# The last pair of a conditioned residual kernel: rows regrouped, sixteen channels computed a second time, and the store split over two issuing engines

## The diff under test

Only the last pair is treated differently. Its output goes to a tile of its own, `last`, and is so ordered that the DRAM rows of 16 KB `k, r, h, e` (row 64k + 16r + 8h + e of the pair) lie in SBUF as `k, h, e, r`: four partitions in a row belong to one `e`. ScalarE writes the last map's columns in that order with four activations in place of one, and two more fill `both_away`. The store of 2 MB is split: ScalarE issues two parts with `e` 0 to 3 of the first batch row; GpSimd issues two parts with `e` 5 to 7 of it and two with all of the second batch row. The 8 rows of 16 KB with `e` = 4 of the first batch row (16 channels) aren't stored from `last`: TensorE computes those 16 channels a second time with eight matmuls, VectorE and ScalarE evict one half each to `spare`, and GpSimd stores them as two transfers of 16 pieces of 4 KB. Before its parts GpSimd also issues small DMAs from `row` to tiles that nothing reads, `aside` (5 rows, one per half) and `aside8` (8 rows, one per away transfer). GpSimd thus issues ten DMAs, of which nine come behind the wait for the evicted last pair.

```diff
@@ -35,6 +35,11 @@
     x_pairs = x.rearrange("(q k) (i u) t -> q (k i) (u t)", k=2, u=2)
     out_pairs = out.rearrange("(q k) (i u) t -> q (k i) (u t)", k=2, u=2)
 
+
+    AWAY = 4
+    last_rows = out_pairs[PAIRS - 1, :, :].rearrange("(k r h e) f -> k h e r f", k=2, r=4, h=2)
+    away_rows = out[B - 2, :, :].rearrange("(m e u) t -> e m u t", e=8, u=2)[AWAY, :, :, :]
+
     ctx = ExitStack()
     with ctx:
         def sb(name, shape, dt=fp32):
@@ -55,12 +60,21 @@
         bias_sb = sb("bias_sb", [C, S1])
         biasT = sb("biasT", [S1, 2, HC])
         bias_of = sb("bias_of", [C, B])
+        biasT_last = sb("biasT_last", [S1, C])
+        biasT_away = sb("biasT_away", [S1, 16])
+        bias_last = sb("bias_last", [C, 2])
+        bias_away = sb("bias_away", [16, 2])
+        last = sb("last", [C, 2 * T])
+        spare = sb("spare", [C, T])
+        aside = sb("aside", [5, 2, 32], int32)
+        aside8 = sb("aside8", [8, 2, 32], int32)
         ident = sb("ident", [C, C])
 
...
+        both_away = sb("both_away", [HC, 2, 16])
...
@@ -138,6 +164,24 @@
                 added = nc.gpsimd.tensor_tensor(map1[:, q % 2, k, :, :], w1_v[:, bass.ds(i1[b % GROUP], 1), :, :], ident_v, ALU.add)
                 if k == 1:
                     added.then_inc(maps_ready[q % SLOTS], 1)
+            for h in range(2):
+
+                nc.gpsimd.dma_start(aside[:, :, h * 16:(h + 1) * 16],
+                                    row[0:5, 0:64].rearrange("p (a b) -> p a b", a=2)[:, :, 0:16]).then_inc(aside_filled[h], LOAD)
+                if h == 0:
+                    pool.wait_ge(hi_out[SLOTS - 1], 2 * TURNS)
+                at = 32 * h
+                nc.gpsimd.dma_start(last_rows[0, h, AWAY + 1:8, :, :],
+                                    last[at + 4 * AWAY + 4:at + 32, :]).then_inc(mid_stored[h], LOAD)
+                nc.gpsimd.dma_start(last_rows[1, h, :, :, :],
+                                    last[HC + at:HC + at + 32, :]).then_inc(high_stored[h], LOAD)
+            for a in range(2):
+
+                nc.gpsimd.dma_start(aside8[:, :, a * 16:(a + 1) * 16],
+                                    row[0:8, 0:64].rearrange("p (a b) -> p a b", a=2)[:, :, 0:16]).then_inc(aside8_filled[a], LOAD)
+                pool.wait_ge(away_out[a], 1)
+                nc.gpsimd.dma_start(away_rows[:, :, a * HALF:(a + 1) * HALF],
+                                    spare[a * HC:a * HC + 16, a * HALF:(a + 1) * HALF]).then_inc(away_stored[a], LOAD)
 
         @block.tensor
         def _(pe):
@@ -148,6 +192,8 @@
             pe.wait_ge(onehot_ready, 1)
             pe.wait_ge(biasT_ready, 1)
             nc.tensor.matmul(acc1[:, 0:B], biasT[:, :, :], onehot[:, :], start=True, stop=True).then_inc(picked, 1)
+            nc.tensor.matmul(acc0[:, CHUNK:CHUNK + 2], biasT_last[:, :], onehot[:, B - 2:B], start=True, stop=True).then_inc(picked_last, 1)
+            nc.tensor.matmul(acc1[0:16, CHUNK:CHUNK + 2], biasT_away[:, :], onehot[:, B - 2:B], start=True, stop=True).then_inc(picked_away, 1)
 
             def combine(slot):
 
@@ -205,6 +251,8 @@
                     pair(s, twos, twos_before if s == 0 else twos, after if wraps else now, loads, begins and s == 0, ends and wraps)
 
             pe.wait_ge(bias_ready, 1)
+            pe.wait_ge(bias_last_ready, 1)
+            pe.wait_ge(bias_away_ready, 1)
             pe.wait_ge(maps_ready[0], 1)
             combine(0)
             group(2, 0, 2, 1, LOAD, True, False)
@@ -212,29 +260,52 @@
                 group(now * 2, now * 2 - 2, now + 1, now, now * LOAD, False, False)
             group(2 * TURNS, 2 * TURNS - 2, TURNS + 1, TURNS, TURNS * LOAD, False, True)
 
+            pe.wait_ge(lo_out[SLOTS - 1], 2 * TURNS)
+            for j in range(T // CHUNK):
+                acc, at = (acc0, acc1)[j // 2], j % 2 * CHUNK
+                for u in range(2):
+                    away = nc.tensor.matmul(acc[0:16, at:at + CHUNK], both_away[:, u, :],
+                                            xt[0:HC, SLOTS - 1, u * T + j * CHUNK:u * T + (j + 1) * CHUNK],
+                                            start=u == 0, stop=u == 1)
+                if j % 2 == 1:
+                    away.then_inc(away_done[j // 2], 1)
+
         @block.vector
         def _(dve):
             dve.wait_ge(row_ready, 1)
             dve.wait_ge(rep_loaded, LOAD)
             nc.vector.tensor_tensor(onehot[:, :], cond_rep[:, :], row[:, :], ALU.is_equal).then_inc(onehot_ready, 1)
             dve.wait_ge(turned, 1)
-            nc.vector.tensor_copy(biasT[:, :, :], acc0[0:S1, 0:C].rearrange("s (i u) -> s u i", u=2)).then_inc(biasT_ready, 1)
+            nc.vector.tensor_copy(biasT[:, :, :], acc0[0:S1, 0:C].rearrange("s (i u) -> s u i", u=2))
+            nc.vector.tensor_copy(biasT_last[:, :].rearrange("c (u s r) -> c u r s", u=2, r=4),
+                                  acc0[0:S1, 0:C].rearrange("c (r s u) -> c u r s", u=2, r=4))
+            nc.vector.tensor_copy(biasT_away[:, :].rearrange("c (m u) -> c m u", u=2),
+                                  acc0[0:S1, 0:C].rearrange("c (m e u) -> c e m u", e=8, u=2)[:, AWAY, :, :]).then_inc(biasT_ready, 1)
             dve.wait_ge(picked, 1)
             nc.vector.tensor_copy(bias_of[:, :], acc1[:, 0:B]).then_inc(bias_ready, 1)
+            dve.wait_ge(picked_last, 1)
+            nc.vector.tensor_copy(bias_last[:, :], acc0[:, CHUNK:CHUNK + 2]).then_inc(bias_last_ready, 1)
+            dve.wait_ge(picked_away, 1)
+            nc.vector.tensor_copy(bias_away[:, :], acc1[0:16, CHUNK:CHUNK + 2]).then_inc(bias_away_ready, 1)
             dve.wait_ge(bias_ready, 1)
 
-            def even_out(q, a):
-
-                nc.vector.tensor_scalar(xt[0:HC, q % SLOTS, a:a + HALF], acc0[0:HC, a:a + HALF],
-                                        bias_of[0:HC, 2 * q:2 * q + 1], None, ALU.add)
-                return nc.vector.tensor_scalar(xt[0:HC, q % SLOTS, T + a:T + a + HALF], acc0[HC:C, a:a + HALF],
-                                               bias_of[HC:C, 2 * q:2 * q + 1], None, ALU.add)
+            def even_out(to, bias, a):
+
+                nc.vector.tensor_scalar(to[0:HC, a:a + HALF], acc0[0:HC, a:a + HALF], bias[0:HC, :], None, ALU.add)
+                return nc.vector.tensor_scalar(to[0:HC, T + a:T + a + HALF], acc0[HC:C, a:a + HALF], bias[HC:C, :], None, ALU.add)
 
             for q in range(PAIRS):
+                to, bias = xt[:, q % SLOTS, :], bias_of[:, 2 * q:2 * q + 1]
+                if q == PAIRS - 1:
+                    dve.wait_ge(bias_last_ready, 1)
+                    to, bias = last[:, :], bias_last[:, 0:1]
                 dve.wait_ge(lo_done0, q + 1)
-                even_out(q, 0).then_inc(lo_out[q % SLOTS], 1)
+                even_out(to, bias, 0).then_inc(lo_out[q % SLOTS], 1)
                 dve.wait_ge(hi_done0, q + 1)
-                even_out(q, HALF).then_inc(hi_out[q % SLOTS], 1)
+                even_out(to, bias, HALF).then_inc(hi_out[q % SLOTS], 1)
+            dve.wait_ge(bias_away_ready, 1)
+            dve.wait_ge(away_done[0], 1)
+            nc.vector.tensor_scalar(spare[0:16, 0:HALF], acc0[0:16, 0:HALF], bias_away[:, 0:1], None, ALU.add).then_inc(away_out[0], 1)
 
         @block.scalar
         def _(act):
@@ -246,27 +317,57 @@
             def copy_maps(q):
 
                 act.wait_ge(combined, q + 1)
+                if q == PAIRS - 1:
+                    crossed = acc1[:, CB:T].rearrange("p (u k c) -> p u k c", u=2, k=2)
+                    for k in range(2):
+                        for u in range(2):
+                            nc.scalar.activation(
+                                both[k * HC:(k + 1) * HC, 1, u, k, :].rearrange("p (v s r) -> p v r s", v=2, r=4),
+                                crossed[k * HC:(k + 1) * HC, u, k, :].rearrange("p (v r s) -> p v r s", v=2, r=4), ACT.Identity)
+                    for u in range(2):
+                        copied = nc.scalar.activation(
+                            both_away[:, u, :].rearrange("p (m v) -> p v m", v=2),
+                            crossed[0:HC, u, 0, :].rearrange("p (v m e) -> p e v m", v=2, e=8)[:, AWAY, :, :], ACT.Identity)
+                    copied.then_inc(both_ready[q % SLOTS], 1)
+                    return
                 nc.scalar.activation(both[:, q % 2, :, :, :], acc1[:, CB:T], ACT.Identity).then_inc(both_ready[q % SLOTS], 1)
 
-            def odd_out(q, v, a):
-
-                return nc.scalar.activation(xt[HC:C, q % SLOTS, v * T + a:v * T + a + HALF], acc1[v * HC:(v + 1) * HC, a:a + HALF],
-                                            ACT.Identity, bias=bias_of[v * HC:(v + 1) * HC, 2 * q + 1:2 * q + 2])
+            def odd_out(to, bias, v, a):
+                return nc.scalar.activation(to[HC:C, v * T + a:v * T + a + HALF], acc1[v * HC:(v + 1) * HC, a:a + HALF],
+                                            ACT.Identity, bias=bias[v * HC:(v + 1) * HC, :])
 
             copy_maps(0)
             for q in range(PAIRS):
```

(42 more changed lines are left out.)

## The computation

```python
def _L0_cond_ref(x, weights, condition):      # weights (16, 128, 128)
    return jnp.einsum('bct,bcd->bdt', x, weights[condition])

def _L1_cond_ref(x, subjects, weights, biases):   # (32, 128, 128), (32, 1, 128)
    out = jnp.einsum('bct,bcd->bdt', x, weights[subjects])
    return out + jnp.transpose(biases[subjects], (0, 2, 1))

x = x + _L0_cond_ref(x, L0_cond_weights, itok_B_0_15)
x = x + _L1_cond_ref(x, itok_B_0_31, L1_cond_weights, L1_cond_biases)
```

## The kernel as it stood

| | |
|---|---|
| median of 3 runs | 642.19 us (642.09 to 642.31) |
| profiled execution | 642.1 us, span 640.3 us |
| busy share of the span | PE 84%, DVE 51%, ACT 50%, POOL 19% |
| DMA engines, mean busy share | 0.9 or more in 39 of 40 slices, 0.6 in the last |
| moved | 271.81 MB, 425 GB/s over the span |
| last store | issued at 623.96 us |

### Its profile

One profiled execution on the slowest core, in us unless ns is written; L12 is line 12 of the kernel. 1 busy time (PEld: TensorE's weight loads), 2 busy tenths in 40 slices (PEclk: granted clock), 3 DMA queues, 4 the chain that ended last, 5 costly groups with the idle time before them and its releaser, 6 DMA issues.

```text
span 640.3 us, 5935 instructions
## 1 busy us (share of the span) xinstructions
PE 538.1 (84%) x2308; PEld 234.1 (37%) x2308; DVE 329.2 (51%) x259; ACT 323.1 (50%) x321; POOL 124.0 (19%) x263
## 2 busy tenths in 40 slices
PE   1899999999889888898898888988988988889870
PEld 0344444444334333333343333333433433334330
DVE  0266666666455455545554555455445544554460
ACT  0466666666455455544554555455445545554450
POOL 2222222222122121221221211212212112122000
PEclk9999999999999999999999999999999999999995
DMA  9999999999999999999999999999999999999996
GB/s 362 434 404 430 431 429 430 432 428 432 434 427 432 433 428 432 433 428 432 432 430 430 433 431 430 430 432 430 431 432 430 429 433 430 430 433 430 429 431 272
DMA packets 18930, 271.81 MB, mean 425 GB/s; under 512 B 2241, under 2 KB 2274, under 8 KB 2274
## 3 DMA queue, kind: packets, MB, share of 16 engines
q1 hardware_dynamic: 9504, 137.37, 50.4%
q10 hardware_dynamic: 9410, 134.26, 49.0%
HBM read 137.40 MB, written 134.22 MB: 424 GB/s over the span
## 4 chain that ended last, share of the span: by engine, by line
DMA 65%; PE 29%; DVE 3%; POOLq 0%; ACT 0%; issue 0%; DVEq 0%; POOL 0%; SPq 0%; ACTq 0%
DMA out_dram<-xt 38%; DMA xt<-in_x_dram 25%; PE acc L160 25%; PE acc L155 4%; DMA w_sb<-in_w_dram 1%; DVE xt L228 1%; DVE xt L230 1%; DVEq L39 0%; ACT L249 0%; POOLq L127 0%; POOLq L130 0%; POOL map0T L137 0%; ACT both L249 0%; POOL map L138 0%; SPq L105 0%
## 5 line engine op out<-in xcount | busy, mean ns | idle before, releaser
L160 PE MATMUL acc<-xt,both 64*128 64x512 f32 x2048 | 472.2, 603 | 69.4 <-DMA xt<-in_x_dram 67.3
L253 ACT ACTIVATE xt<-acc,bias_of 64x1024 f32<-64x1024 f32 x256 | 283.6, 1108 | 282.4 <-PE acc L160 280.1
L228 DVE TENSOR_SCALAR xt<-acc,bias_of 64x1024 f32<-64x1024 f32 x128 | 163.3, 1276 | 279.1 <-PE acc L160 279.1
L160 PEld LDWEIGHTS acc<-xt,both 64*128 64x128 f32 x2048 | 189.6, 187 | 320.7 <-issue 210.8
L230 DVE TENSOR_SCALAR xt<-acc,bias_of 64x1024 f32<-64x1024 f32 x128 | 165.0, 1289 | 1.9
L137 POOL TENSOR_TENSOR map0T<-w0T_sb,ident 128x128 f32<-128x128 f32 x128 | 65.5, 512 | 467.0 <-PE acc L155 455.3
L155 PE MATMUL acc<-map,map0T 128*128 128x256 f32 x256 | 73.3, 409 | 1.0 <-POOL map L138 1.0
L138 POOL TENSOR_TENSOR map<-w_sb,ident 128x128 f32<-128x128 f32 x128 | 65.4, 511 | 0.0
L155 PEld LDWEIGHTS acc<-map,map0T 128*128 128x128 f32 x256 | 43.8, 191 | 52.4 <-issue 36.4
L249 ACT ACTIVATE both<-acc 128x512 f32<-128x512 f32 x64 | 38.2, 597 | 0.7
L249 ACT ACT_TABLE_LOAD x1 | 1.3, 1283 | 17.4 <-PE acc L155 17.4
(11 more groups left out here) (3 smaller groups left out, 0.3 us busy)
## 6 DMA issues: line engine op xcount, KB each, us to landing
xt<-in_x_dram SPq DMA_DIRECT2D x64, 2048.0 KB, 27.0
out_dram<-xt ACTq DMA_DIRECT2D x64, 2048.0 KB, 40.4
w_sb<-in_w_dram SPq DMA_DIRECT2D x1, 2048.0 KB, 9.4
w0T_sb<-in_w0T_dram SPq DMA_DIRECT2D x1, 1024.0 KB, 4.8
cond_sb<-in_conds_dram ACTq DMA_DIRECT2D x1, 1.0 KB
bias_sb<-in_bias_dram ACTq DMA_DIRECT2D x1, 16.0 KB, 9.4
cond_rep<-in_conds_dram ACTq DMA_DIRECT2D x1, 16.0 KB, 11.0
```

Source lines behind the costliest of these rows:

```text
L160: return nc.tensor.matmul(acc[:, j * CHUNK:(j + 1) * CHUNK], both[k * HC:(k + 1) * HC, buf, u, k, :], xt[k * HC:(k + 1) * HC, slot, u * T ...
L228: nc.vector.tensor_scalar(xt[0:HC, q % SLOTS, a:a + HALF], acc0[0:HC, a:a + HALF], bias_of[0:HC, 2 * q:2 * q + 1], None, ALU.add)
L253: return nc.scalar.activation(xt[HC:C, q % SLOTS, v * T + a:v * T + a + HALF], acc1[v * HC:(v + 1) * HC, a:a + HALF], ACT.Identity, bias=b ...
```

## Forecast, written ahead of the run

The prediction took DMA to bound the kernel where the change acts, at the very end few of its 16 engines. It summed 642.2 - 4.1 (earlier data end) + 1.0 (kept back by GpSimd's issues) = 639.1 us, range 636.8 to 643.0.

## Timing with the edit

New time over old: 0.9955, so close to no change.

| | before | after |
|---|---|---|
| median | 642.23 us (642.03 to 642.74, 6 runs) | 639.37 us (639.17 to 639.49, 6 runs) |
| ratio | | 0.9955 (95% interval 0.9942 to 0.9967) |
| span of the profiled execution | 640.3 us | 637.4 us |

The change takes 2.9 us off. First the end of the span after the change, in the view by stretches that the earlier trace rows show of before: each engine's busy time and number of instructions, the granted clock, the DMA share and GB/s.

A forecast was written before the change was run, and what follows sets the result against it.

The forecast's parts named there:

- The mechanism of its gain: Last store: if engine 4 is the late one, leaving it out ends data near 634.9 us in place of 639.
- The mechanism of its loss: After the last eviction: GpSimd must issue nine DMAs, about 1 us each, with the last landing near 635.5 to 636 us.
- the two terms of its sum: Whole kernel: 4.1 us taken off 642.2 us for the earlier data end, 1.0 us added back.
- One or two engines are still at work 4 to 5 us after the others: End of the last store before the change: 33 to 49 GB/s, at about 27 GB/s an engine, is one or two engines.
- its strongest rival: Last store: late engine not the one spared, or GpSimd issues take 1.5 to 2 us; 643.5 us; slower by over 0.2%: 0.18.
- Transfers end at 634.9 us, 4.1 us earlier: Last store: with engine 4 late and spared, data ends near 634.3 + 0.6 = 634.9 us in place of 639.
- GpSimd's issues keep back 1 us, about 1 us each, the last near 633 us: Behind the last eviction: nine GpSimd issues, about 1 us each, last near 633 us; 1.0 us added to the time.
- the last landing: End of the last store: the transfer GpSimd issues last, near 633 us, lands near 635.5 to 636 us.
- The extra activations delay the last pair by perhaps 1 us, which the backlog hides: Last map: six activations in place of one, 0.6 us, delay the last pair by perhaps 1 us, hidden by the backlog.
- The extra matmuls run beside the transfers: Last pair: the eight extra matmuls, 0.6 us each, run beside the transfers.

## Afterwards

### Why the prediction was right in its outcome, and where its terms were off

The prediction was 639.1 us; 639.37 us was measured. The mechanism of its gain held. The mechanism of its loss didn't, and the two terms of its sum were off in opposite directions, so part of the closeness is luck.

**The main cause.** One of the 16 DMA engines falls behind all others over the whole run: it takes 9.82 us for each pair of load and store where the other fifteen take 9.725 us. At the end it works alone from 635.7 to 639.4 us. The change gives it no share of the last store: 8 packets of 16 KB, 4.86 us of its time. All transfers then end at 635.6 us, where those of the fifteen others already ended before (635.7 us). Two runs show that this is the gain. With the last store regrouped and split just the same but this engine given its 8 packets, the kernel took 642.50 us, that of before 642.12 us. With another engine, the third in place of the fifth, spared, it took 643.55 us, and one engine again worked alone until about 639.3 us.

**"One or two engines are still at work 4 to 5 us after the others": right in kind, too long in size.** The DMA share of 0.04 to 0.08 in the last microseconds before was enough to see it; 0.06 is one engine of 16. It was one engine, 3.7 us behind the latest other and 6.1 us behind the first. That the late one is the one that the diff spares was an assumption, made explicit by an "if": no row of before told which engine was late. It could have been wrong. The prediction named that as its strongest rival, at 643.5 us, and the run that spared the third engine took 643.55 us: it lost 1.4 us instead of gaining 2.9 us.

**"Transfers end at 634.9 us, 4.1 us earlier": a term too optimistic by 0.4 us.** The prediction let the other engines end near 634.3 us, where the DMA share falls to a third, and added 0.6 us for 16 KB. But the latest of the fifteen ended near 635.7 us already before: the 49 GB/s between 635 and 636 us were the late engine and another one. The 0.6 us didn't show: without the transfers of the sixteen channels the last transfer ended near 635.65 us too. So the transfers ended 0.7 us later than forecast. The end of before lay later too, at 639.4 and not 639 us. That makes 3.7 us at the transfers and not 4.1.

**"GpSimd's issues keep back 1 us, about 1 us each, the last near 633 us": wrong in its size and its mechanism.** An issue took 0.55 us, and the last ended at 630.16 us, when the DMA share was still 1 (1.06 in 630 to 631 us). Without the transfers of the sixteen channels, so with the last issue 3.8 us earlier (at 626.4 us), the kernel took 638.45 us, about 0.9 us less and not 3 us, and its last transfer ended at the same time. That the transfers ended at 635.6 us, as the prediction had it for the last landing (635.5 to 636 us), is luck: the engines' own backlog ended there. What was kept back is elsewhere: the span goes on for 1.7 us behind the last transfer where it went on for 0.9 us before. Most of that is the wait for the last semaphore event, 1.04 us after the last packet in place of 0.45 us. In place of one DMA the last store is now eight, two of ScalarE and six of GpSimd, with four small ones of GpSimd beside them. Every one of GpSimd's ten leaves 16 events, and at the end they come some 0.19 us apart. With the third engine spared, six of them in such a row put the last event 1.34 us behind the last packet, and the stretch was 2.0 us; in the three other runs it was 0.3 to 0.6 us, and the stretch 1.0 to 1.2 us. This is read from the records; no run changed the number of events alone. The other 0.2 us, behind the last event, stays open. The measured sum is 3.7 - 0.8 = 2.9 us, the predicted one 4.1 - 1.0 = 3.1 us: the two terms were off in opposite directions.

**"The extra activations delay the last pair by perhaps 1 us, which the backlog hides": half right.** They cost 0.9 us on ScalarE, but no delay came of it, and so nothing for the backlog to hide: TensorE then waits for the load of the last pair and starts it at 614.01 us (before: 614.17 us). "The extra matmuls run beside the transfers" was right. The trace has them as 16 of 0.59 us that keep TensorE busy for 7.0 us, where the prediction's eight of 0.6 us make 4.8 us. They end near 628.1 us, and GpSimd's last issue waits for the eviction behind them until 629.6 us, which cost nothing at the transfers.

**The small DMAs that nothing reads**, of which the prediction didn't speak by themselves, are needed. Without them the kernel took 643.65 us, slower than before the change, with five to six engines at work after 636 us. The page DMA: Bandwidth & Descriptors of the Trainium skill, in its section "Why a DMA increments its semaphore by 16 and not by 1", says of transfers that use fewer than 16 engines that ScalarE's take the lowest-numbered ones, and that GpSimd's take consecutive ones from a cursor that goes round. This run agrees: counted out by that rule the first four engines get 16.5 rows of 16 KB in place of 8. At 0.61 us a row that is an estimated 5.2 us beyond an ordinary end of 633 to 635.7 us, and the transfers ended at 640.7 us.

### What to carry to other kernels

Where DMA bounds a kernel, look at the last microseconds of the DMA share in fine stretches: a tail at one sixteenth was one late engine here, and giving that engine less of the last transfer is worth up to the length of that tail, whatever the average says. Which engine is late a share doesn't tell; here only a run with another one spared did. The gain stops where the other engines end, so read their end, not the point at which the share begins to fall. A transfer that is cut so that it uses less than all engines needs its engines counted out, since a few rows on the wrong ones can cost more than the whole change gains: here the kernel went from 639.4 to 643.7 us. And splitting a last transfer has a price behind it: here the span went on for 1.7 us after the last packet in place of 0.9 us.

### What the runs showed of the hardware

One DMA engine, the fifth in the order in which rows are spread, was slower than the other fifteen by 1% throughout: its packets of 16 KB took mostly 613 to 636 ns where 611 ns is usual, and it fell back by 0.10 us a pair, in both kernels. In the last store that put it 6.1 us behind the first engine and 3.7 us behind the latest other. The page DMA: Bandwidth & Descriptors of the Trainium skill, in its section "Latency and other measured facts", names engines 7 and 15 as usually the slower ones in traces. Here it was another: sparing the fifth, number 4 if the order of spreading is that of the numbers, was what helped, and the measurement decides. What slows it wasn't tried.

Each DMA issued by GpSimd raised its semaphore in 16 events, whatever its size. Where one engine's last writes for six DMAs lay within 0.1 us, the six events came 0.19 us apart, the last of them 1.34 us behind the last packet.

An issue of a DMA on GpSimd took 0.54 to 0.58 us in the nine behind the last eviction, whether for 640 bytes or for 512 KB; the first of the ten, at 591.4 us, took 0.73 us. ScalarE's two issues for 256 KB each took 0.75 and 1.10 us, against 0.34 us for one of 2 MB before.
